# A selective-scan kernel: the diagonals of B laid out by transfers through zeroed memory instead of by VectorE

## What was changed

`dg` is no longer written by VectorE. ScalarE copies B from PSUM into `b_s` (128 places x 8 x 16). A transfer writes those rows of 16 values into `dgx`, a zeroed array in device memory, one row each 512 elements (`DIAG_PITCH`). Reading `dgx` with a pitch of 496 shifts each line by 16 elements against the last, so that a square block with the values on its diagonal comes back: eight transfers for each half h, of 16 partitions each, write it to `dg`. For that `dg` is laid out with time outside and state inside, so TensorE's moving operand has an inner step of 16 elements (64 B) where it had 1. In the SP queue the new transfers are put ahead of the C rows, the store of the result is cut in two, and one `both_halves` moves behind the load of the next tile's input. The turning of B for phase 0 moves from step 41 to step 35.

```diff
-N_CONSTS = 37 + 128 // TQ
+N_CONSTS = 37
...
-S_BT = {6: 1, 41: 0}
-
-BUILD = {20: (0, 0), 21: (0, 2), 22: (0, 1), 23: (0, 3), 25: (1, 0), 26: (1, 2), 27: (1, 1), 28: (1, 3)}
+S_BT = {6: 1, 35: 0}
+
+DIAG_ROWS = 16
+DIAG_PITCH = 512
+DIAG_PAD = 256
...
-        mask_q = sb("mask_q", [128, TQ])
...
-        dg = sb("dg", [128, 2, 4, NS * TQ])
+        dg = sb("dg", [128, 2, 4, TQ * NS])
+        b_s = sb("b_s", [128, 8, NS])
...
+        dgx = nc.dram_tensor("dgx", (8, 129 * DIAG_PITCH), F32, kind="Internal").ap()
...
-
-        (bt_ready, dg_done, dbu_ready, da_done, scan_done, hc_done, ysum_done, ye_done) = [
-            sem(n + "_1") for n in "bt_ready dg_done dbu_ready da_done scan_done hc_done ysum_done ye_done".split()]
+        dg_cleared, dg_out = sem("dg_cleared"), sem("dg_out")
+        dg_in = [sem(f"dg_in{h}") for h in range(2)]
+
+        (bt_ready, bs_done, dbu_ready, da_done, scan_done, hc_done, ysum_done, ye_done) = [
+            sem(n + "_1") for n in "bt_ready bs_done dbu_ready da_done scan_done hc_done ysum_done ye_done".split()]
...
+        DGS = 128 // DIAG_ROWS * 16
...
+                zeros = dg[:].rearrange("p h k x -> p (h k x)")[:, 0:8 * 129 * DIAG_PITCH // 128]
+                sp.dma_start(dgx.rearrange("k x -> (k x)").rearrange("(p y) -> p y", p=128), zeros).then_inc(dg_cleared, 16)
+                sp.wait_ge(dg_cleared, 16)
...
-                def store(b):
+                def store(b, part):
                     T = b - 1
+                    own = range(TW // 2 * part, TW // 2 * part + TW // 2)
...
                     places = []
-                    for w in range(TW):
+                    for w in own:
...
-                    for w, dst in enumerate(places):
+                    for w, dst in zip(own, places):
...
+                def b_rows_out(T, f):
+
+                    phase = T * 2 + f
+                    sp.wait_ge(bs_done, phase + 1)
+                    spots = dgx[:, DIAG_PAD:DIAG_PAD + 128 * DIAG_PITCH].rearrange("k (p x) -> p k x", x=DIAG_PITCH)
+                    sp.dma_start(spots[:, :, 0:NS], b_s[:]).then_inc(dg_out, 16)
+
+                def diagonals(T, f, h):
+
+                    phase = T * 2 + f
+                    if later(phase):
+                        sp.wait_ge(dbu_ready, phase * (SPP * INPUTS) + (LAST_STEP[h] + 2 - SPP) * INPUTS)
+                    sp.wait_ge(dg_out, phase * 16 + 16)
+                    wide = DIAG_ROWS * NS
+                    for q in range(128 // DIAG_ROWS):
+                        first = DIAG_PAD + q * DIAG_ROWS * DIAG_PITCH
+                        lines = dgx[4 * h:4 * h + 4, first:first + DIAG_ROWS * (DIAG_PITCH - NS)].rearrange(
+                            "k (r x) -> r k x", x=DIAG_PITCH - NS)
+                        col = q * DIAG_ROWS % TQ * NS
+                        sp.dma_start(dg[DIAG_ROWS * q:DIAG_ROWS * q + DIAG_ROWS, h, :, col:col + wide],
+                                     lines[:, :, 0:wide]).then_inc(dg_in[h], 16)
+
                 def body(b):
                     if has(b):
+                        diagonals(b, 0, 1)
                         c_rows(b, 0, 1)
                     if has(b - 1):
                         load_base(b)
                     if has(b):
                         both_halves(b, 0, 2)
                         both_halves(b, 1, 0)
+                        b_rows_out(b, 1)
                     if has(b + 1):
                         shift_rows(b)
                     if has(b):
                         both_halves(b, 1, 1)
+                        diagonals(b, 1, 0)
                         c_rows(b, 1, 0)
                         both_halves(b, 1, 2)
+                        diagonals(b, 1, 1)
                         c_rows(b, 1, 1)
                     if has(b + 1):
                         c_out(b, 0)
                         c_out(b, 1)
+                        b_rows_out(b + 1, 0)
                         both_halves(b + 1, 0, 0)
                     if has(b - 1):
-                        store(b)
+                        store(b, 0)
+                    if has(b + 1):
+                        diagonals(b + 1, 0, 0)
+                    if has(b - 1):
+                        store(b, 1)
                     if has(b + 1):
                         c_rows(b + 1, 0, 0)
...
                     if has(b + 2):
                         if has(b - 1):
                             sp.wait_ge(stored, b * STORES)
                         else:
                             sp.wait_ge(pp_ready, uses_before(b, "cen") + 1)
                         load_act(b + 2)
+                    if has(b + 1):
+                        both_halves(b + 1, 0, 1)
...
-                               (eye3, 0.0), (ident, 0.0), (mask, 0.0), (mask_q, 0.0), (pick_b, 0.0), (one_row, 0.0), (eps1, LNEPS),
+                               (eye3, 0.0), (ident, 0.0), (mask, 0.0), (dg, 0.0), (pick_b, 0.0), (one_row, 0.0), (eps1, LNEPS),
...
-                    if i < WPX * 2 // TQ:
-                        fill_diag(mask_q[:], -TQ * i, [[-1, TQ]]).then_inc(consts, 1)
-                        n += 1
...
                         if p % SPP // 2 in (0, 2):
-                            pe.wait_ge(dg_done, phase * 8 + 4 * h + 2 * s + 2)
+                            pe.wait_ge(dg_in[h], phase * DGS + DGS)
...
                                 dst = dbu[p % 2][JC * g:JC * g + JC, TOK * v + 256 * k:TOK * v + 256 * k + 256].rearrange(
                                     "p (m t) -> p m t", t=WPX)
                                 col = 128 * (2 * k + s) + JB * h + JC * (J % 2)
-                                last = nc.tensor.matmul(dst[:, :, TQ * e:TQ * e + TQ], du_t[its, j, col:col + JC],
-                                                        dg[its, h, 2 * k + s, MG * TQ * g:MG * TQ * g + MG * TQ].rearrange(
-                                                            "p (m t) -> p m t", t=TQ), start=True, stop=True)
+                                by_state = dg[its, h, 2 * k + s, :].rearrange("p (t n) -> p n t", n=NS)
+                                last = nc.tensor.matmul(dst, du_t[its, j, col:col + JC], by_state[:, MG * g:MG * g + MG, :],
+                                                        start=True, stop=True)
...
                     if later(phase):
-                        pe.wait_ge(dg_done, phase * 8)
+                        pe.wait_ge(bs_done, phase)
...
+                def b_rows(T, f):
+
+                    phase = T * 2 + f
+                    act.wait_ge(bt_ready, phase + 1)
+                    if later(phase):
+                        act.wait_ge(dg_out, phase * 16)
+                    nc.scalar.activation(b_s[:].rearrange("p (h k) n -> p h k n", h=2),
+                                         b_t[:, 0:8 * NS].rearrange("p (k h n) -> p h k n", h=2, n=NS),
+                                         ACT.Copy).then_inc(bs_done, 1)
...
+                        if p - 1 in S_BT:
+                            f = S_BT[p - 1]
+                            if has(b + 1 - f):
+                                b_rows(b + 1 - f, f)
...
-                def diagonals(T, f, h, blk):
-
-                    phase = T * 2 + f
-                    dve.wait_ge(bt_ready, phase + 1)
-                    if later(phase):
-                        dve.wait_ge(dbu_ready, phase * (SPP * INPUTS) + (LAST_STEP[h] + blk % 2 + 1 - SPP) * INPUTS)
-                    col = 2 * NS * blk + NS * h
-                    nc.vector.tensor_tensor(dg[:, h, blk, :].rearrange("p (n t) -> p n t", t=TQ),
-                                            b_t[:, col:col + NS].unsqueeze(2).broadcast_to([128, NS, TQ]),
-                                            mask_q[:].unsqueeze(1).broadcast_to([128, NS, TQ]), ALU.mult).then_inc(dg_done, 1)
...
-                        for first, f in ((0, 1), (SPP, 0), (-SPP, 1)):
-                            if p - first in BUILD:
-                                T = b + 1 if first == SPP else b
-                                if first < 0:
-                                    f = 0
-                                if has(T):
-                                    diagonals(T, f, *BUILD[p - first])
```

More of the change, by code:

```diff
@@ L900, in body @@
                         c_out(b, 1)
+                        b_rows_out(b + 1, 0)
                         both_halves(b + 1, 0, 0)
                     if has(b - 1):
-                        store(b)
+                        store(b, 0)
[3 more added lines that the diff above has]
+                        store(b, 1)
                     if has(b + 1):
                         c_rows(b + 1, 0, 0)
-                        both_halves(b + 1, 0, 1)
                     if has(b + 2):
```

## What the kernel has to compute

```python
B, C = x.shape[:2]; DN = 2 * C; N = 16; K = 4; DT_R = (C + 15) // 16
xs = jnp.stack([x0, x1, x0[:, :, ::-1], x1[:, :, ::-1]], axis=1)
x_dbl = jnp.einsum('bkdl,kcd->bkcl', xs, x_proj_w)
dts, Bs, Cs = x_dbl[:, :, :DT_R], x_dbl[:, :, DT_R:DT_R + N], x_dbl[:, :, DT_R + N:]
delta = jax.nn.softplus(jnp.einsum('bkrl,kdr->bkdl', dts, dt_w) + dt_b[None, :, :, None])
def step(h, inp):
    u_l, d_l, B_l, C_l = inp
    dA = jnp.exp(d_l[..., None] * A)
    h = h * dA + (d_l * u_l)[..., None] * B_l[:, :, None, :]
    y = jnp.einsum('bkdn,bkn->bkd', h, C_l)
    return (h, y)
```

## The kernel as it stood

| | |
|---|---|
| time, median of 3 | 30381.55 us (30365.71 to 30402.03) |
| span of the profiled execution | 30366.3 us |
| TensorE busy | 28362.2 us, 93% |
| VectorE busy | 27712.9 us, 91% |
| GpSimd busy | 24944.8 us, 82% |
| ScalarE busy | 24382.5 us, 80% |
| transfers | 3039.73 MB, mean 100 GB/s, engines 48.1% busy for the main queue |

### Its profile

How to read it: one execution, slowest core, us unless ns; L and a number is a source line. 1 busy time by engine, 2 the same in 40 slices (tenths; PEclk the granted TensorE clock), 3 DMA queues, 4 the chain that set the end, 5 groups by cost and what they waited for, 6 DMA issues and landing times.

```text
span 30366.3 us, 995916 instructions
## 1 busy us (share of the span) xinstructions
PE 28362.2 (93%) x406126; PEld 12071.6 (40%) x406126; DVE 27712.9 (91%) x18511; ACT 24382.5 (80%) x39002; POOL 24944.8 (82%) x7411
## 2 busy tenths in 40 slices
PE   8999799999999999999999999999999999999998
PEld 2333344444444444444444444444444444444443
DVE  7888799999999999999999999999999999999998
ACT  4555688888888888888888888888888888888887
POOL 0000599999999999999999999999999999999998
PEclk9999999999999999999999999999999999999999
DMA  3333455555545555555555555555555555555554
GB/s 84 90 87 90 82 101 103 100 103 101 104 100 105 100 104 101 104 101 105 100 104 101 103 101 104 101 103 101 104 101 104 101 103 100 105 101 104 100 104 92
DMA packets 4881853, 3039.73 MB, mean 100 GB/s; under 512 B 3395312, under 2 KB 4198256, under 8 KB 4856880
## 3 DMA queue, kind: packets, MB, share of 16 engines
q1 hardware_dynamic: 4869824, 2905.98, 48.1%
q0 software_dynamic: 8560, 77.41, 0.8%
HBM read 2325.71 MB, written 444.78 MB: 91 GB/s over the span
## 4 chain that ended last, share of the span: by engine, by line
PE 54%; ACT 13%; DVE 10%; issue 8%; DMA 3%; SPq 1%; POOL 1%; DVEq 0%; ACTq 0%; POOLq 0%
PE dbu L1058 21%; PE pp L1153 10%; PE yb L1077 9%; DVE state L1512 6%; ACT state L1284 4%; DVE dg L1502 2%; PE pp L1146 2%; DMA xa<-act_d 2%; PE pp L1126 2%; PE pp L1134 1%; PE pp L1115 1%; PE pp L1182 1%; PE pp L1160 1%; PE pp L1135 1%; DMA dlx<-dd 1%
## 5 line engine op out<-in xcount | busy, mean ns | idle before, releaser
L1512 DVE TENSOR_TENSOR_SCAN state<-state,dbu 128x1024 f32<-128x1024 f32 x9408 | 21088.7, 2273 | 1825.8 <-PE dbu L1058 1768.1
L976 POOL TENSOR_TENSOR state<-state,cc 128x2048 f32<-128x2048 f32 x4704 | 21339.9, 4565 | 248.2 <-DVE state L1512 122.9
L1284 ACT ACTIVATE state<-dl,a_neg 128x512 f32<-128x512 f32 x18816 | 12325.3, 712 | 16.5 <-PE yb L1077 4.9
L1058 PE MATMUL dbu<-dg,du_t 64*32 64x256 f32 x301056 | 10226.5, 382 | 646.0 <-DVE state L1512 381.9
L1058 PEld LDWEIGHTS dbu<-dg,du_t 64*32 64x32 f32 x301056 | 4857.0, 106 | 6707.2 <-issue 5568.0
L1077 PE MATMUL yb<-state,mask 128*32 128x512 f32 x37632 | 5031.0, 607 | 5.8 <-POOL state L976 4.6
L1502 DVE TENSOR_TENSOR dg<-b_t,mask_q 128x1024 f32<-128x1024 f32 x3136 | 3759.5, 1199 | 53.0 <-PE b_t L1094 53.0
L984 POOL TENSOR_TENSOR dd<-sp_r,sp_w 128x512 f32<-128x512 f32 x1176 | 1507.0, 1281 | 1834.1 <-ACT sp_w L1372 1833.4
L1372 ACT ACTIVATE sp_w<-pp 128x256 f32<-128x256 f32 x2352 | 903.7, 384 | 2042.9 <-PE pp L1153 2039.8
L230 POOL DMA_DIRECT2D act_d<-acted x32 | 16.2, 507 | 3075.4 <-DVE mixed L501 2784.0
L1153 PE MATMUL pp<-sp_a,minus 128*128 128x256 f32 x4704 | 1650.0, 432 | 466.0 <-ACT ye L1312 263.3
(11 more groups left out here) (176 smaller groups left out, 27557.6 us busy)
## 6 DMA issues: line engine op xcount, KB each, us to landing
dl<-dlx SPq DMA_DIRECT2D x4704, 256.0 KB, 4.7
cc<-cd SPq DMA_DIRECT2D x3136, 256.0 KB, 5.4
dlx<-dd SPq DMA_DIRECT2D x1176, 252.0 KB, 3.2
shifted<-in_x SPq DMA_DIRECT2D x384, 392.0 KB, 12.6
xs<-ye SPq DMA_DIRECT2D x1176, 112.0 KB, 6.0
xs<-ye SPq DMA_DIRECT2D x588, 128.0 KB, 5.9
image<-in_x SPq DMA_DIRECT2D x32, 1176.0 KB, 24.2
act_d<-acted POOLq DMA_DIRECT2D x32, 1176.0 KB, 6.7
```

What stands on the lines that cost most here:

```text
L976: nc.gpsimd.tensor_tensor(its, its, cc[:, h, :, :].rearrange("p s x -> p (s x)"), ALU.mult).then_inc(hc_done, 1)
L1058: last = nc.tensor.matmul(dst[:, :, TQ * e:TQ * e + TQ], du_t[its, j, col:col + JC], dg[its, h, 2 * k + s, MG * TQ * g:MG * TQ * g + MG * ...
L1284: nc.scalar.activation(state[:, slot, :, m * WPX:m * WPX + WPX].rearrange("p (q k) t -> p q k t", k=2), by_place(dl[:, J // 2, 2 * h + J % ...
L1512: nc.vector.tensor_tensor_scan(its, its, dbu[p % 2][:], 0.0, ALU.mult, ALU.add).then_inc(scan_done, 1)
```

## On the chip

Run time went up by 24.0%.

| | before | after |
|---|---|---|
| time, median of 3 | 30381.55 us (30365.71 to 30402.03) | 37681.62 us (37663.44 to 37683.59) |
| span of the profiled execution | 30366.3 us | 37679.6 us |
| TensorE busy / idle | 28362.2 / 2004.1 us | 36184.2 / 1495.4 us |
| VectorE busy | 27712.9 us | 24804.6 us |

The kernel became slower: ratio 1.2399, 95% interval [1.2377, 1.2421]. The profiled execution's span lies inside the three timed ones.

The account below looks back on a forecast made before the run. TensorE was taken to bound the second stage, about 27.0 ms. Returned waits of 482 us plus 220 us of handoffs, less 10 us for the longer queue, gave about 690 us gain: 29,690 us, range 29,100 to 30,600.

Parts of the forecast that it names:

- the strongest way to a slower kernel: TensorE's dbu products read at a 64 B stride; if a quarter slower, about 32,250 us; slower in all had chance 0.30.
- the transfers land in time: About 2.1 MB more per tile in the queue loading the C rows, expected in time, with some 10 us lost.
- TensorE's waits for VectorE: Second stage: TensorE's waits for scans and diagonal builds, 41.0 + 12.6 us in the stretch, 482 us scaled, should go.
- 220 us of other handoffs: Under a fifth of TensorE's other 1,240 us idle, mostly shared PSUM bank handoffs, pulled in by a VectorE no longer lagging.
- VectorE's 3760 us of builds: 3136 diagonal builds taken off VectorE, 3759.5 us busy; most lay beside TensorE's work and returns nothing.
- TensorE sets the pace in this stage: Second stage, about 27.0 ms: TensorE is busy 2809 us of a 3,000 us stretch, so only its idle time can return.

## Looking back

### Why the prediction was wrong

The forecast was a gain of about 690 us, to 29,690 us; the kernel took 37,682 us, 7300 us more than before.

**Main cause: the read of TensorE.** The forecast's sum carried nothing for the new step of 64 B between the elements of TensorE's moving operand. It named that step as the strongest way to a slower kernel, but priced it as "a quarter slower", and gave slower a chance of 0.30 in all. The product's busy time rose by 77% instead, from 10226.5 to 18074.0 us. Its instructions went from 382 to 602 ns in the mean; in the chain of waits a step's 32 instructions went from 1.02 to 1.86 us, and times 9408 steps that is 7.9 ms. With this layout and read alone, VectorE still building the diagonals and no new transfer, the kernel took 36,593 us. With everything else of the change kept and only the order of the walk turned (time outside, four adjacent states inside, the output scattered in PSUM instead), the instructions were back at a median of 376 ns and the kernel took 33,402 us. With VectorE building the diagonals in a layout that is read at a step of 16 B, the read was no cheaper than at 64 B (625 ns in the mean, 37,387 us). That the strided read is the cause is shown from both sides; what in the step costs is narrowed down only. It fits that each element lies in 16 bytes of its own, but a cost of any innermost step other than one element fits too, as a step of 8 B wasn't run.

The Trainium skill, "SBUF — State Buffer", section "Door 1: The DMA port swizzle", describes lines of 16 bytes and a penalty for every access that crosses to a new one. These runs agree with that: four adjacent elements and then a jump cost nothing that shows (376 ns), single elements at 16 or 64 B do (627 and 603 ns, medians). The same note puts the stride that is still free at 4 fp32; a step of four elements cost the full price here, and the measurement decides. It also says that any non-contiguous access to PSUM slows matmuls significantly; here a write at a step of 256 B left the median at 376 ns, and for this pattern the measurement decides again.

**The step that failed next: "the transfers land in time".** The forecast took a DMA share of 0.52 as room and booked 10 us. The share says nothing of when a transfer can start and who waits for it. The diagonals can only be fetched once TensorE has used the old half for the last time, and it wants the new half four steps later; in between stand a queue that first waits for and issues the exchange of the step sizes (delta, written to device memory and read back in another layout), 3.65 us to issue eight transfers, and 4.5 us from issue to landing. Once the read was made cheap again, TensorE stood still for 277.9 us of a stretch of 3000 us before this product, with stops of 4.3 and 7.4 us in a tile, and after such a stop the granted clock was 0.50 to 0.54, so that the next 32 instructions took 1.96 us instead of 1.09. This put the kernel at 33,402 us, 3.0 ms above the kernel before. With the same traffic landing in memory that TensorE doesn't read (the scan fed zeros, its instructions as long as before), and looked for only 16 steps later, it took 30,331 us, so that it was the waiting and what follows from it, not the traffic and not the rest of the new order in the queue. With correct diagonals and the transfers of the second half moved ahead of the exchange in the queue it took 31,013 us, 2389 us less than without the move and 629 us more than before. In the kernel as changed the slow product hid most of it: about 84 us of waits in 3000 us, 966 us over the span, and 1088 us between that kernel and the one with the slow read alone.

**The gain was mis-sized too.** The forecast counted TensorE's waits for VectorE (482 us over the stage) as returned, and 220 us of other handoffs. The kernel with the fast read and with nobody waiting for the diagonals (30,331 us) was only 52 us faster than before (ratio 0.9983 [0.9973, 0.9992]). In it the waits for VectorE did fall, from 55.2 to 11.5 us of 3000 us, but TensorE then waited for ScalarE: 29.5 us for its squares for the layer norm, which isn't among the ten largest waits before, and 23.3 instead of 7.5 us for its read of the turned inputs (the transposed delta u) out of the one shared PSUM bank. TensorE's idle time fell by 21.3 us of 3000 us, not by the 54 us of waits for VectorE. And the forecast took TensorE's busy time as given: over the span it grew by 93 us, while the idle time fell by 139 us. GpSimd, 92% busy in the stage as before, waited 103.0 us instead of 15.1 us for its C rows. Whether the C rows came later because of the traffic or because of their place in the queue wasn't tried.

What was right: that most of VectorE's 3760 us of builds stood beside TensorE's work and return little; that TensorE sets the pace in this stage; and that the 64 B step was where the case could turn.

### What to carry to other kernels

When a layout is turned for the sake of whoever writes the buffer, look first at how TensorE walks it as a moving operand. Here, in float32, it was enough to keep runs of four adjacent elements (16 bytes) innermost and to put the scatter on the side of the PSUM output. Before work moves from an engine to the transfer queue, write down from the trace the moment when the buffer comes free, the moment when it is wanted again, and all that the queue does in between; the share of busy DMA engines doesn't answer that. And when four engines stand at 84 to 94% of a stage, expect that a good part of a wait taken from one of them turns up at the next handoff, as it did here.

### What the runs showed of the hardware that was not expected

- A float32 moving operand of 256 elements per partition, instructions on 64 rows by 32 columns that overlap (32 of them in 1.02 us at unit step): 376 ns median at unit step and at groups of four adjacent elements that begin 64 B apart, 603 ns at a step of 64 B, 627 ns at 16 B. So the price doesn't grow with how far the next element lies; that it comes when no element shares its 16 bytes with its neighbour fits all four, and isn't told apart from a price on any innermost step other than one element.
- A PSUM output written at a step of 256 B ran at the same 376 ns as a contiguous one.
- A stop of TensorE of 4 to 7 us in a kernel that otherwise keeps it 94% busy was paid twice: the granted clock was 0.50 to 0.54 in the 3 us behind it. With two such stops per tile and a smaller one TensorE's busy time was 1229 us longer over the span than before, beside 1819 us of added idle time; with the same traffic and the stops gone it was only 93 us longer.
